# Weights converted to bf16 by the DMA, the diagonals built on GpSimd alone, evictions ahead of exponentials, and the causal mask added by a TensorE product

**Profiler page.** One profiled execution on the slowest core, in us unless ns is written; L12 is line 12 of the kernel. 1 busy time (PEld: TensorE's weight loads), 2 busy tenths in 40 slices (PEclk: granted clock), 3 DMA queues, 4 the chain that ended last, 5 costly groups with the idle time before them and its releaser, 6 DMA issues.

```text
span 3652.3 us, 56027 instructions; the slowest of 8 cores (3614.5 to 3652.3 us)
## 1 busy us (share of the span) xinstructions
PE 3073.3 (84%) x14973; PEld 1515.7 (41%) x15268; DVE 1769.6 (48%) x3925; ACT 990.7 (27%) x2011; POOL 1159.6 (32%) x1976
## 2 busy tenths in 40 slices
PE   3589888888888888888887887887659999999998
PEld 2344444444444444444443444444324444444444
DVE  4523666666666765666665676667630000000000
ACT  4522333333333333333332333334220000000000
POOL 2213222222222222222222222222224544454442
PEclk7799989999999999989899999999869999999999
DMA  7614465564545545456545565556963555555552
GB/s 222 203 61 106 94 117 106 109 116 104 112 109 116 117 105 108 109 111 125 108 99 104 113 119 108 107 108 125 221 168 116 174 148 150 149 148 148 146 149 81
DMA packets 753087, 460.18 MB, mean 126 GB/s; under 512 B 619272, under 2 KB 666768, under 8 KB 752784
## 3 DMA queue, kind: packets, MB, share of 16 engines
q1 hardware_dynamic: 631472, 222.68, 30.9%
q0 software_dynamic: 50880, 166.76, 17.0%
q10 hardware_dynamic: 70432, 67.13, 5.7%
HBM read 258.74 MB, written 50.86 MB: 85 GB/s over the span
## 4 chain that ended last, share of the span: by engine, by line
PE 59%; DMA 13%; issue 11%; DVE 8%; POOL 4%; ACT 3%; ACTq 1%; SPq 1%; DVEq 0%; POOLq 0%
PE pw L1035 23%; PE pb L840 22%; PE pb L977 6%; DMA wst<-wq 5%; PE psS L948 4%; DVE st L554 3%; POOL wreg L788 3%; DMA xs<-x_tok 2%; DMA wst<-wo 2%; DMA wst<-wv 2%; DMA pt<-pr 2%; DMA wst<-wk 1%; PE pb L972 1%; ACT pr L692 1%; DVE st L454 1%
## 5 line engine op out<-in xcount | busy, mean ns | idle before, releaser
L840 PE MATMUL pb<-big,wreg 128*128 128x512 bf16 x5828 | 1480.0, 393 | 12.9 <-issue 3.7
L692 ACT ACTIVATE pr<-psS,st 128x1024 bf16<-128x1024 f32 (+7 forms) x768 | 659.6, 862 | 1610.8 <-DVE st L554 817.4
L840 PEld LDWEIGHTS pb<-big,wreg 128*128 128x128 bf16 x6016 | 595.0, 101 | 680.7 <-issue 83.8
L554 DVE TENSOR_REDUCE st<-psS 128x1 f32<-128x1024 f32 (+7 forms) x768 | 700.1, 912 | 114.3 <-PE psS L948 59.1
L1035 PE MATMUL pw<-big,wreg 128*128 128x512 bf16 x2758 | 620.7, 380 | 4.0 <-ACT gt L743 0.7
L819 POOL TENSOR_SCALAR dhi<-id_b,st 128x128 bf16<-128x128 bf16 x512 | 209.5, 420 | 1096.5 <-DVE st L576 489.1
L788 POOL CAST wreg<-wst 128x512 bf16<-128x512 f32 x568 | 349.2, 615 | 561.5 <-PE pb L840 258.8
L597 DVE TENSOR_TENSOR gt<-gt,pw 128x512 f32<-128x512 f32 x128 | 88.1, 688 | 834.6 <-PE pw L1035 788.3
L948 PE MATMUL psS<-k,qr 128*128 128x512 bf16 (+3 forms) x1270 | 376.4, 363 | 85.0 <-ACT pr L692 81.8
L1035 PEld LDWEIGHTS pw<-big,wreg 128*128 128x128 bf16 x2816 | 275.7, 98 | 334.8 <-issue 4.9
L972 PE MATMUL pb<-dhi,ones 128*128 128x256 bf16 x256 | 74.3, 290 | 346.1 <-DVE dlo L585 171.2
(11 more groups left out here) (74 smaller groups left out, 1824.5 us busy)
## 6 DMA issues: line engine op xcount, KB each, us to landing
wst<-wo POOLq DMA_DIRECT2D x256, 256.0 KB, 4.4
wst<-wq POOLq DMA_DIRECT2D x248, 256.0 KB, 3.5
xs<-x_tok SPq DMA_DIRECT2D x64, 512.0 KB, 5.7
xt<-xT SPq DMA_DIRECT2D x128, 256.0 KB, 3.9
outT<-gt ACTq DMA_DIRECT2D x128, 256.0 KB, 4.1
ctxs<-cst ACTq DMA_DIRECT2D x256, 64.0 KB, 1.6
wst<-wv POOLq DMA_DIRECT2D x60, 256.0 KB, 3.4
wst<-wk POOLq DMA_DIRECT2D x56, 256.0 KB, 3.8
```

What stands on the lines that cost most here:

```text
L554: e.reduce_max(st[:, NM + u % 12:NM + u % 12 + 1], psS[:, o:o + n], axis=AX.X, negate=True).then_inc(S["v_mx"], 1)
L692: e.activation(pr[u % 5][:, 0:n], psS[:, u % 3 * 1024:u % 3 * 1024 + n], AF.Exp, bias=bias, scale=1.0, accum_out=st[:, SM + u % 16:SM + u ...
L840: ins = e.matmul(bank[:], ring_w(sl, c), xnt(c, tc), start=(c == 0), stop=(c == NEC - 1))
```

**Starting point.**

| | before |
|---|---|
| device time, median of 3 (us) | 3656.45 (3655.87 to 3761.38) |
| profiled execution: its time / span of its slowest core (us) | 3654.31 / 3652.3 |
| spans of the 8 cores (us) | 3614.5 to 3652.3 |
| mean granted TensorE clock of the slowest core | 0.926 |
| PE / DVE / ACT / POOL busy | 84% / 48% / 27% / 32% |

**Task.**

```python
xn = layernorm(x)                                   # x: [8, 2048, 4096] f32
q, k, v = xn @ Wq.T, xn @ Wk.T, xn @ Wv.T           # 32 query heads, 8 key/value heads, 128 wide
q, k = rope(q), rope(k)
scores = einsum(q, k) / sqrt(128); scores = where(causal, scores, min)
ctx = softmax(scores) @ v
s = ctx @ Wo.T
r = 8 * softmax(xn @ Wr.T + br)                     # router over 8 experts
g = silu(2 * einsum(xn @ A, B, r))                  # low-rank (16) experts
out = x + s * g
```

**Patch.** Every weight and table is loaded by a GpSimd DMA straight into its bf16 place, with conversion in the transfer, where before a DMA brought f32 into one of two staging tiles and GpSimd cast it. In the first stage quarters 0 and 3 are normalised by ScalarE and 1 and 2 by GpSimd (before: 0 and 2, 1 and 3), with seven `xs` tiles in place of six, the rope comes after the statistics' last step, and ScalarE normalises quarter 0 ahead of the last eviction of the block before. VectorE splits the reciprocal sums (two columns) into high and low, and GpSimd builds both diagonals from them. A chunk that ends in the first half of a step is evicted ahead of that step's exponentials. The causal mask, now bf16, is added in PSUM by a product of the identity with it, accumulated on the scores' last 128 columns. `pr` has seven tiles in place of five. The loads of Wo are quarters (1024 columns) in place of eighths.

```diff
-XS = 6
+XS = 7
+NPR = 7
+MIDDLE = {}
 ...
             ENDS[_hs // 2].append(_m // 32)
+            MIDDLE[_m // 32] = _hs % 2 == 0
 ...
-        def load_piece(e, a):
-
-            if a >= 2:
-                e.wait_ge(S["g_w"], a - 1)
-            landed = S["d_w%d" % (a % 2)] if a < IN_PIECES else S["d_p%d" % (a % 2)]
-            e.dma_start(out=wst[a % 2][:], in_=stream(a)[0]).then_inc(landed, 16)
+        def load_eighth(e, n):
+
+            if n >= RING:
+                sl, j = divmod(n - RING, 8)
+                if j == 7:
+                    e.wait_ge(S["t_proj"], 4 * sl + 4)
+                else:
+                    e.wait_ge(S["t_wfree"], 7 * sl + j + 1)
+            kind, i = SLICES[n // 8]
+            e.dma_start(out=ring_dst(n), in_=wsrc[kind][128 * i:128 * i + 128, 512 * (n % 8):512 * (n % 8) + 512]
+                        ).then_inc(S["d_s%d" % (n % RING)], 16)
 ...  run_vector, maxima
-                        if b == units(s) - 1:
-                            d = psS[:, o + n - 128:o + n]
-                            e.tensor_tensor(d, d, mask[:], ALU.add).then_inc(S["v_mask"], 1)
-                            e.wait_ge(S["v_mask"], s + 1)
                         e.reduce_max(st[:, NM + u % 12:NM + u % 12 + 1], psS[:, o:o + n], axis=AX.X,
                                      negate=True).then_inc(S["v_mx"], 1)
 ...  run_vector, sums
-                if s >= 2 and (s - 2) % 2 == 1 and s - 2 < NSTEP:
-
-                    k = (s - 2) // 2
-                    e.wait_ge(S["g_hi"], k + 1)
-                    if k >= 2:
-                        e.wait_ge(S["t_pv"], k - 1)
-                    for t in range(2):
-                        rc = st[:, RC + 2 * (k % 4) + t:RC + 2 * (k % 4) + t + 1]
-                        ins = e.scalar_tensor_tensor(dlo[k % 2][:, 128 * t:128 * t + 128], id_b[:], rc,
-                                                     dhi[k % 2][:, 128 * t:128 * t + 128], ALU.mult, ALU.subtract)
-                    ins.then_inc(S["v_lo"], 1)
+
+                    hi = rhi[:, 2 * (k % 4):2 * (k % 4) + 2]
+                    e.wait_ge(S["v_rcp"], k + 1)
+                    e.tensor_copy(hi, rc).then_inc(S["v_rhi"], 1)
+                    e.wait_ge(S["v_rhi"], k + 1)
+                    e.tensor_tensor(st[:, RL + 2 * (k % 4):RL + 2 * (k % 4) + 2], rc, hi, ALU.subtract
+                                    ).then_inc(S["v_rlo"], 1)
 ...  run_scalar, first stage
+                e.wait_ge(S["v_nmr"], tb + 1)
+                norm(4 * tb)
                 if tb:
                     xevac(4 * tb - 1)
-                e.wait_ge(S["v_nmr"], tb + 1)
-                norm(4 * tb)
-                norm(4 * tb + 2)
+                norm(4 * tb + 3)
 ...  run_scalar, attention
+                    for ci in ENDS[s]:
+                        if MIDDLE[ci]:
+                            evac_ring(ci)
                     for b in range(units(s)):
 ...
                     for ci in ENDS[s]:
-                        evac_ring(ci)
+                        if not MIDDLE[ci]:
+                            evac_ring(ci)
 ...  run_gpsimd
-                    e.wait_ge(S["v_rcp"], k + 1)
+                    e.wait_ge(S["v_rlo"], k + 1)
                     if k >= 2:
                         e.wait_ge(S["t_pv"], k - 1)
                     for t in range(2):
-                        rc = st[:, RC + 2 * (k % 4) + t:RC + 2 * (k % 4) + t + 1]
-                        ins = e.tensor_scalar(dhi[k % 2][:, 128 * t:128 * t + 128], id_b[:], rc, 0.0, ALU.mult, ALU.add)
-                    ins.then_inc(S["g_hi"], 1)
-                for p in CASTS[s]:
-                    cast(p)
+                        c = 2 * (k % 4) + t
+                        e.tensor_scalar(dhi[k % 2][:, 128 * t:128 * t + 128], id_b[:], st[:, RC + c:RC + c + 1], 0.0,
+                                        ALU.mult, ALU.add)
+                        ins = e.tensor_scalar(dlo[k % 2][:, 128 * t:128 * t + 128], id_b[:],
+                                              st[:, RL + c:RL + c + 1], 0.0, ALU.mult, ALU.add)
+                    ins.then_inc(S["g_diag"], 1)
+                for n in LOADS[s]:
+                    load_eighth(e, n)
 ...  run_tensor, scores
+                    diagonal = b == units(s) - 1 and i + w == n
                     ins = e.matmul(psS[:, o:o + w], head_q(s), kk[hg // 4 % 2][:, 1024 * b + i:1024 * b + i + w],
-                                   start=True, stop=True)
+                                   start=True, stop=not diagonal)
+                    if diagonal:
+                        ins = e.matmul(psS[:, o + w - 128:o + w], id_b[:], mask[:], start=False, stop=True)
 ...  run_tensor, contexts
-                e.wait_ge(S["v_lo"], k + 1)
+                e.wait_ge(S["g_diag"], k + 1)
```

More of the change, by code:

```diff
@@ L79 @@
             ENDS[_hs // 2].append(_m // 32)
+            MIDDLE[_m // 32] = _hs % 2 == 0
         if _m % 128 >= 96 and _m % 4 == 3:
             USED[8 * (_m // 128) + (_m % 32) // 4] = _hs // 2
[L86 to L107, removed]
+IN_EIGHTHS = 12
+BEFORE = 28
+LOADS = [[] for _ in range(NSTEP + LAG + 4)]
+for _e in range(BEFORE, 8 * NSL):
+    LOADS[max(USED.get(_e - RING, 0), 0)].append(_e)
 def unit(s, b):
@@ L205 @@
     NAMES = (
-        "d_con d_x0 d_x1 d_x2 d_x3 d_x4 d_x5 d_w0 d_w1 d_p0 d_p1 d_lows d_vt0 d_vt1 "
-        "d_tr0 d_tr1 d_tr2 d_tr3 d_tr4 d_ctx0 d_ctx1 d_low d_xT0 d_xT1 d_xT2 d_xT3 "
+        "d_con d_x0 d_x1 d_x2 d_x3 d_x4 d_x5 d_x6 d_s0 d_s1 d_s2 d_s3 d_s4 d_s5 d_s6 d_s7 d_s8 d_s9 d_s10 d_s11 "
+        "d_q0a d_q0b d_cs0 d_cs1 d_cs2 d_cs3 d_bc0 d_bc1 d_o00 d_o01 d_o02 d_o03 d_o10 d_o11 d_o12 d_o13 "
+        "d_o20 d_o21 d_o22 d_o23 d_lows d_vt0 d_vt1 "
+        "d_tr0 d_tr1 d_tr2 d_tr3 d_tr4 d_tr5 d_tr6 d_ctx0 d_ctx1 d_low d_xT0 d_xT1 d_xT2 d_xT3 "
         "d_in0 d_in1 d_in2 d_in3 d_in4 d_in5 "
         "d_o0 d_o1 d_o2 d_o3 d_o4 d_o5 d_o6 d_o7 "
-        "v_con v_bn v_agg v_rec v_nmr s_std s_aff g_aff t_tr s_xev g_w t_wfree "
+        "v_con v_bn v_agg v_rec v_nmr s_std s_aff g_aff t_tr s_xev t_wfree "
         "t_R s_lg t_r1 v_rmx s_rex v_rrc v_rsc t_r2 v_sc8 t_ex s_scE v_lows "
-        "t_proj t_q0 s_evac v_rot v_rope t_S v_mask v_mx v_nb s_exp v_sum v_rcp g_hi v_lo t_pv v_rb v_ctx "
+        "t_proj t_q0 s_evac v_rot v_rope t_S v_mx v_nb s_exp v_sum v_rcp v_rhi v_rlo g_diag t_pv v_rb v_ctx "
         "t_B s_silu t_W v_gate g_add"
@@ L250, in build_nc @@
         wreg = ctx.enter_context(sb("wreg", [128, 10240], BF16))
-        wst = [ctx.enter_context(sb("wst%d" % i, [128, 512], F32)) for i in range(2)]
         k0 = ctx.enter_context(sb("k0", [128, T], BF16))
@@ L257, in build_nc @@
         ones = ctx.enter_context(sb("ones", [128, 128], BF16))
-        mask = ctx.enter_context(sb("mask", [128, 128], F32))
+        mask = ctx.enter_context(sb("mask", [128, 128], BF16))
         st = ctx.enter_context(sb("st", [128, 128], F32))
+        rhi = ctx.enter_context(sb("rhi", [128, 8], BF16))
         cosb, sinb, lows = wreg[:, 6144:8192], wreg[:, 8192:10240], wreg[:, 8192:10240]
@@ L281, in build_nc @@
             k1 = c2.enter_context(sb("k1", [128, T], BF16))
-            pr = [c2.enter_context(sb("pr%d" % i, [128, 1024], BF16)) for i in range(5)]
+            pr = [c2.enter_context(sb("pr%d" % i, [128, 1024], BF16)) for i in range(NPR)]
             v1 = c2.enter_context(sb("v1", [128, T], BF16))
@@ L313, in build_nc @@
         C_EPS, C_RMX, C_RSM, C_RRC = 106, 108, 112, 116
-        NM, NB, SM, RS, RC = 0, 12, 24, 40, 48
+        NM, NB, SM, RS, RC, RL = 0, 12, 24, 40, 48, 56
         def ring_dst(e):
@@ L331, in bc_w @@
             return src[:, eb % 16 * 128:eb % 16 * 128 + 128]
[L333 to L356, removed]
@@ new lines, in load_tables, with load_wo @@
+        def load_tables(e, tc):
+            c = slice(512 * tc, 512 * tc + 512)
+            e.dma_start(out=cosb[:, c], in_=cos_t[:, c]).then_inc(S["d_cs%d" % tc], 16)
+            e.dma_start(out=sinb[:, c], in_=sin_t[:, c]).then_inc(S["d_cs%d" % tc], 16)
+        def load_wo(e, eb, part):
+            e.dma_start(out=ww[eb % 3][:, 1024 * part:1024 * part + 1024],
+                        in_=wo[128 * eb:128 * eb + 128, 1024 * part:1024 * part + 1024]
+                        ).then_inc(S["d_o%d%d" % (eb % 3, part)], 16)
@@ L368, in head_q, with normalised @@
             return qr[:, o:o + 128]
+        def normalised(e, g):
+            tb, q = divmod(g, 4)
+            if q in (0, 3):
+                e.wait_ge(S["s_aff"], 2 * tb + (1 if q == 0 else 2))
+            else:
+                e.wait_ge(S["g_aff"], 2 * tb + q)
         def attention_over(e):
@@ L382, in run_sync @@
             e.dma_start(out=xs[5][0:8, 256:384], in_=eexpf[:, :]).then_inc(S["d_con"], 16)
-            e.dma_start(out=mask[:], in_=maskf[:, :]).then_inc(S["d_con"], 16)
-            a = 0
+            e.dma_start(out=xs[5][:, 512:640], in_=maskf[:, :]).then_inc(S["d_con"], 16)
             for tb in range(TBL):
@@ L387, in run_sync @@
```

(132 more changed lines are left out.)

**Effect.** The kernel now needs 9.2% less time.

| | before | after |
|---|---|---|
| device time, median of all runs (us) | 3708.91 of 4 (3655.87 to 3925.89) | 3322.01 of 4 (3311.23 to 3403.48) |
| ratio of the times, 95% interval | | 0.9076 (0.9013 to 0.914) |
| profiled execution: its time / span (us) | 3654.31 / 3652.3 | 3314.45 / 3312.9 |
| mean granted clock of that core | 0.926 | 0.964 |
| first stage / attention / rest, of that span (us) | 316 / 2393 / 943 | 289 / 2088 / 936 |

What follows compares the result with a forecast made beforehand. TensorE was taken to set the time from the first stage's end to the output product, held up by waits and clock: 3656 - 205 - 70 + 45 - 30 = 3396 us; predicted 3400 us, between 3300 and 3540.

Steps and rivals of the forecast that it cites:

- Waits, 205 us recovered: In attention, TensorE's waits for low diagonal, eviction and exponential scale to about 310 us; two thirds, 205 us, recovered.
- the third wait: TensorE's wait for an exponential in attention, 49.6 us of 1800 us, which the change was to take at its source.
- the first: TensorE's wait for the low diagonal, 106.3 us in 1800 us of attention, to be taken at its source.
- The change takes all three waits at their source: In attention, low diagonal, eviction and exponential no longer stand behind other work; 249 us of waits in 1800 us.
- Clock, 70 us: In attention, fewer gaps should raise TensorE's mean clock from 0.92 to about 0.955, gaining 70 us.
- Mask products, 45 us lost: In attention, 512 added mask products on TensorE at 90 ns each lose 45 us.
- First stage and passage, 30 us: First stage and passage to the output product lose the casts on GpSimd and gain perhaps 30 us.
- The other side, converting transfers that land later or crowd the transposes: Only about 40 us of attention's waiting goes, mask products eat it: 3670 us; within 2% was given 0.07.

**Why the prediction came near, and where its reasons failed.**

All waits here are of 1600 us of attention, 500 to 2100 us, where no other stretch is named.

**The main cause.** GpSimd's list had casts in it that waited for a transfer to land in one of two staging tiles, 149 us, and everything behind them waited too: the high diagonal, on VectorE the low one and the next maximum, on TensorE the contexts, 98 us. With the conversion in the transfer alone (and the new first stage that came with it, 34 us) the kernel took 3451 us against 3656 before, 205 us of the 340. With the three other parts and no conversion it took 3616 to 3637 us. Busy time on GpSimd is not the cost: 186 us of spare copies, which wait for nothing but each other, left the full change at 3310 to 3313 us. Nor is the wait for a free slot of the weights' ring, 137 us before and 242 us after. That it is the landing, and not also the wait for each cast's own end (138 us, of which the copies brought back 30), is read from the trace and was not tried by itself.

The parts are not additive. From 3451 us, evictions and mask together took the kernel to 3262, and the diagonals on GpSimd back up to 3314. While the casts stood, evictions and mask took only 85 us off where they took 190 without them, because TensorE then waited 146 us for the diagonal instead.

**Waits, 205 us recovered: the size right, partly by luck.** The forecast scaled TensorE's waits for the low diagonal, for an eviction and for an exponential to 310 us over the whole of attention and counted two thirds. TensorE's idle time in attention fell by 438 - 219 = 219 us. As forecast, other waits came up, 39 us for transposes and context evictions against 4 before. But the third wait did not shrink at all, and most of the first went for another reason than the one named first.

**"The change takes all three waits at their source": wrong for two of the three.** The eviction was right: with it back behind the exponentials its wait is 86 us again and the kernel 96 us longer. The wait for exponentials stayed, 44.0 us before and 49.4 after. The low diagonal's wait, 98 us before, did vanish, but not because it left VectorE's list: with the low diagonal back on VectorE, behind the next maxima, TensorE waits 15.3 us for it and the kernel is 50 us faster (3262 us). The forecast named VectorE's queue first and the casts second; the runs put nearly all of it on the casts. It had no price for the split and the move to GpSimd, a loss of some 50 us with the casts (3569 against 3625) as without them.

**Clock, 70 us: right in kind, too small.** The forecast had the stage going from 0.92 to 0.955. It went from 0.91 to 0.96, and in the middle of the stage from 0.92 to 0.98. The busy time fell by 1955 - 1869 = 86 us net of the mask products; with about 28 us for those, the clock gave some 114 us, an estimate that puts all the rest down to it. The Trainium skill, "TensorE: Matmul & The Clock Gate", Part 1, says that "the default state is throttled, and activity releases the throttle". The trace agrees. From 1500 to 1604 us in the kernel before, the three 8 us stretches in which TensorE worked only 3.98 to 4.71 us had a mean granted clock of 0.90 to 0.97 and the ones right behind them 0.68 to 0.87, a mixture of the 1.2 and the 2.4 GHz level; the seven others were at 1.00, the 2.4 GHz level.

**Mask products, 45 us lost: too large by 17, and the benefit not priced.** A product that follows a score product ends 0.055 us after it, so 512 of them are about 28 us, where the forecast put 90 ns by division of another group's busy time. More important, the addition had stood between scores and exponential. The forecast counted that relief among the reasons for the recovered waits, without a price of its own. With the mask back on VectorE and no mask products the kernel is 82 us slower and TensorE's wait for exponentials 72.7 instead of 49.4 us. The product is a net gain, where the sum held it as a loss.

**First stage and passage, 30 us: right.** They gave 27 and 7 us. The forecast had TensorE half idle in the first stage; it was idle for 36% of it.

**The other side, converting transfers that land later or crowd the transposes: half true and nearly harmless.** They land a median of 4.5 us after issue, where a plain one with its cast took 3.5 and 0.6 us, and the DMA engines are busier (0.68 of attention against 0.57). Transposes took a median of 3.3 us in both kernels, and TensorE's wait for them rose from 3.8 to 19.9 us. But no wait of TensorE for `wreg` stands in the list: the ring of 12 eighths is issued far enough ahead.

The sum was 3396 us; the profiled execution took 3314, inside the range of 3300 to 3540 but near its lower end. The 82 us between are the clock (44 too little), the mask products (17 too much), the waits (14 too little) and first stage and passage (4 too little), but for 3 us of rounding. That the total held owes something to luck: the relief from the mask addition and the loss by the diagonals on GpSimd, both without a price, have opposite signs.

**What to carry to other kernels.**

When a wait names an engine, follow that engine's list backwards: the named instruction may be late because of an unrelated one ahead of it that waits for a transfer. Take such waits out of lists that carry short work on the critical path, and do it first, for until then other repairs only make room for that wait. Moving work to an idle engine is a separate question, and is to be timed by itself: here it cost 50 us that the rest of the change hid.

**What the runs showed of the hardware.**

- Extra GpSimd copies of 186 us in 1600 us left VectorE's long operations as long as they were: its copy `rbs` 421 ns against 420, its rotary products 423 and 470 ns against 420 and 478. Short ones grew: the operations of one or two columns with two SBUF inputs from 160 and 161 ns to 178 and 177, the cast of two columns from 172 to 203. The Trainium skill, "GPSIMD Engine Reference", section 8 (Key points), says that GpSimd shares its SBUF interfaces with VectorE, with contention for instructions in a 2-port mode or with two SBUF inputs. The trace agrees in the short operations with two inputs; in the rotary products, which have two such inputs as well, no run here shows a cost.
- Taking the casts off GpSimd, with the low diagonal still on VectorE, shortened that operation from 367 to 347 ns and the joining of two maxima from 186 to 160 ns. That is some 11 us of VectorE in 1600 us, and no rival to the 98 us that TensorE had waited for the diagonal.
- A transfer that converts f32 to bf16 wrote half the bytes (128 KB counted for 256 KB) and took 4.5 us to land against 3.5 us, under a DMA load of 0.66 against 0.54 in 500 to 2100 us; how much of the extra is the conversion and how much the load was not separated. Its issue held GpSimd 0.53 us, as the plain one's did (0.54 us).
- A bf16 product of 128 columns accumulated on the columns just written added 0.055 us at full clock, by the starts and modelled ends of its neighbours in the timeline, a quarter of its recorded 0.219 us.
